# Attention with its maxima contracted over 64 rows, two heads stacked in rings of their own

### What is the reference?

```python
q = (x @ wq.T).reshape(B, S, num_heads, D)
k = (x @ wk.T).reshape(B, S, num_heads, D)
v = (x @ wv.T).reshape(B, S, num_heads, D)
scores = jnp.einsum('bqhd,bkhd->bhqk', q, k) * scale
probs = jax.nn.softmax(scores, axis=-1)
out = jnp.einsum('bhqk,bkhd->bqhd', probs, v).reshape(B, S, H)
return out @ wo.T
```

### Which lines change?

The pieces get operands of their own, `q_guard` and `k_guard`, two slots each. They hold eight of the nine pairs of parts (without the third part times the third), 64 rows to a head, and two heads are stacked in the 128 rows. `place` numbers the pieces so that consecutive ones belong to the two heads of such a stack, and the pieces of a unit are issued as two adjacent pairs. The scores keep all 128 rows and all nine pairs; their ring has three slots in place of four. The guards are loaded from the same scratch as the stacks, with 32 more transfers a quad, and the order of the loads is another.

```diff
-        RING = 4
+        RING, GUARDS = 3, 2
...
+        q_guard = sb("q_guard", [P, GUARDS, QUAD // 2, L], BF16)
+        k_guard = sb("k_guard", [P, GUARDS, QUAD // 2, L], BF16)
...
+        def place(n):
+
+            return n // (2 * QT * NB) * 2 + n % 2, n // (2 * NB) % QT, n // 2 % NB
...
+                def load_guards(i):
+
+                    if i:
+                        sp.wait_ge(guard_in, i * GUARDED)
+                    if i >= GUARDS:
+                        sp.wait_ge(mx_ready, i - GUARDS + 1)
+                    parts_landed(i)
+                    for t, guard in enumerate((q_guard, k_guard)):
+                        for x in range(3):
+                            for y in range(3):
+                                if x * y == 4:
+                                    continue
...
+                                    sp.dma_start(guard[r:r + HD, i % GUARDS], rows[par]).then_inc(guard_in, 16)
...
-                    if b < 2:
-                        load_stacks(b)
+                    if b < GUARDS:
+                        load_guards(b)
+                load_stacks(0)
                 load_shift(0)
-                for i in range(2, RING):
+                for i in range(1, RING):
                     load_stacks(i)
                 for dst, src in expert_loads:
                     sp.dma_start(dst, src).then_inc(expert_load, 16)
-                for i in range(NQUAD - RING):
-                    load_shift(i + 1)
-                    sp.wait_ge(pv_done, (i + 1) * NB)
-                    load_stacks(i + RING)
-                for i in range(NQUAD - RING + 1, NQUAD):
-                    load_shift(i)
+                load_guards(2)
+                load_shift(1)
+                for i in range(NQUAD):
+                    if i + 3 < NQUAD:
+                        load_guards(i + 3)
+                    if i + 2 < NQUAD:
+                        load_shift(i + 2)
+                    if i + RING < NQUAD:
+                        sp.wait_ge(pv_done, (i + 1) * NB)
+                        load_stacks(i + RING)
...
-                    h, q, half = n // (QT * NB), n // NB % QT, n % NB
-                    s = i % RING
-                    nc.tensor.matmul(next_slot(), q_stack[0:KM, s, h, q * P:(q + 1) * P],
-                                     k_stack[0:KM, s, h, half * HB:(half + 1) * HB],
+                    h, q, half = place(n)
+                    s, r = i % GUARDS, slice(h % 2 * KG, (h % 2 + 1) * KG)
+                    nc.tensor.matmul(next_slot(), q_guard[r, s, h // 2, q * P:(q + 1) * P],
+                                     k_guard[r, s, h // 2, half * HB:(half + 1) * HB],
                                      start=True, stop=True).then_inc(slot_filled, 1)
...
                     for pair in range(2):
                         if ahead[0] < NQUAD:
                             scores(*ahead, pair)
-                        if more:
-                            piece(ahead_i, first + pair)
+                        if more and pair == 0:
+                            piece(ahead_i, first)
+                            piece(ahead_i, first + 1)
```

More of the change, by code:

```diff
@@ L36 @@
 KM = 96
+KG = 64
 KX = P
@@ L723, in attention @@
         stack_in = sem("h_stack_in")
+        guard_in = sem("h_guard_in")
         slot_filled = sem("h_slot_filled")
@@ L740, in attention @@
         STACKED = 16 * 2 * PAIRS
+        GUARDED = 16 * 2 * 2 * (PAIRS - 1)
         with nc.Block() as block:
@@ L744, in _, with parts_landed @@
             def _(sp):
+                def parts_landed(i):
+                    for t in range(2):
+                        sp.wait_ge(parts_out[t], (i // PER + 1) * 48)
+                def load_guards(i):
[9 more added lines that the diff above has]
+                                    continue
+                                rows = scratch[i, t, x if t == 0 else y].rearrange("(n two d) t -> two d n t", two=2, d=HD)
+                                for par in range(2):
+                                    r = par * KG + (x * 3 + y) * HD
+                                    sp.dma_start(guard[r:r + HD, i % GUARDS], rows[par]).then_inc(guard_in, 16)
                 def load_stacks(i):
@@ L750, in load_stacks @@
                         sp.wait_ge(ring_set, (i + 1) * SET)
-                    for t in range(2):
-                        sp.wait_ge(parts_out[t], (i // PER + 1) * 48)
+                    parts_landed(i)
                     for t, stack in enumerate((q_stack, k_stack)):
@@ L927, in unit @@
                     if more and first == 0:
-                        pe.wait_ge(stack_in, (ahead_i + 1) * STACKED)
+                        pe.wait_ge(guard_in, (ahead_i + 1) * GUARDED)
                     if u == TOK1 and i:
@@ L937, in unit @@
                     if u + 1 == UNITS and i + 1 < NQUAD:
+                        pe.wait_ge(stack_in, (i + 2) * STACKED)
                         pe.wait_ge(shift_in, (i + 2) * 48)
@@ L955, in _ @@
                     if EARLY[b]:
-                        pe.wait_ge(stack_in, STACKED)
+                        pe.wait_ge(guard_in, GUARDED)
                     for n in range(sum(EARLY[:b]), sum(EARLY[:b + 1])):
@@ L966, in _ @@
                 pe.wait_ge(const, CONST)
-                pe.wait_ge(stack_in, 2 * STACKED)
+                pe.wait_ge(guard_in, 2 * GUARDED)
                 for n in range(LEAD * PACE):
                     piece(1, n)
+                pe.wait_ge(stack_in, STACKED)
                 pe.wait_ge(shift_in, 48)
@@ L1063, in pieces @@
                     for n in range(lo, hi):
-                        nc.vector.reduce_max(mpiece[:, i % 2, n:n + 1], next_slot(), AX).then_inc(slot_emptied, 1)
+                        h, q, half = place(n)
+                        col = (h * QT + q) * NB + half
+                        nc.vector.reduce_max(mpiece[:, i % 2, col:col + 1], next_slot(), AX).then_inc(slot_emptied, 1)
                 def row_maxima(i):
```

### What did one profiled run look like?

How to read it: one execution, slowest core, us unless ns; L and a number is a source line. 1 busy time by engine, 2 the same in 40 slices (tenths; PEclk the granted TensorE clock), 3 DMA queues, 4 the chain that set the end, 5 groups by cost and what they waited for, 6 DMA issues and landing times. The chain is left out here.

```text
span 2009.9 us, 20994 instructions
## 1 busy us (share of the span) xinstructions
PE 1708.7 (85%) x7504; PEld 714.8 (36%) x7504; DVE 1513.7 (75%) x2307; ACT 956.4 (48%) x1126; POOL 462.7 (23%) x239
## 2 busy tenths in 40 slices
PE   5687777787767635999999999999999789999997
PEld 2232332332322311233333333333332555555554
DVE  1889999999999465888888888888883445545455
ACT  3556347347343120366666666666668322222221
POOL 1556566555666444000000000000000100000000
PEclk9798898999889755799999999999999889999998
DMA  2000000000000022421111111111000000000000
GB/s 61 1 0 0 1 0 0 1 0 0 0 0 0 18 83 76 92 45 25 25 25 25 26 25 25 29 31 29 10 2 1 1 0 6 5 5 5 5 5 10
DMA packets 28674, 35.24 MB, mean 18 GB/s; under 512 B 6824, under 2 KB 14768, under 8 KB 28592
## 3 DMA queue, kind: packets, MB, share of 16 engines
q1 hardware_dynamic: 28592, 34.17, 8.0%
HBM read 25.37 MB, written 8.39 MB: 17 GB/s over the span
## 5 line engine op out<-in xcount | busy, mean ns | idle before, releaser
L1064 DVE TENSOR_REDUCE mpiece<-banks 128x1 f32<-128x512 f32 x1024 | 641.8, 682 | 90.1 <-PE banks L880 84.0
L1004 ACT ACTIVATE probs<-psS 128x1024 f32<-128x1024 f32 x512 | 496.2, 1021 | 274.3 <-PE psS L896 273.9
L880 PE MATMUL banks<-k_stack,q_stack 96*128 96x512 bf16 x1024 | 371.6, 401 | 23.1 <-DVE mpiece L1064 23.1
L326 POOL TENSOR_TENSOR state<-state,cbc 128x1024 f32<-128x1024 f32 x128 | 307.4, 2402 | 229.2 <-DVE state L644 228.4
L896 PE MATMUL psS<-q_stack,k_stack 128*128 128x512 bf16 x1024 | 305.6, 381 | 1.1 <-ACT probs L1004 0.8
L414 PE MATMUL psY<-state,ident 128*128 128x512 f32 x512 | 282.4, 635 | 1.5 <-POOL state L326 1.5
L906 PE MATMUL banks<-probs,vq 128*32 128x512 f32 x2048 | 273.3, 605 | 0.0
L401 PE MATMUL psB<-stack,sel 96*128 96x512 bf16 x256 | 107.8, 422 | 142.5 <-DVE state L644 139.7
L1358 ACT ACTIVATE gate<-psA 128x512 f32<-128x512 f32 x128 | 76.3, 597 | 284.2 <-PE psU L1328 284.2
L880 PEld LDWEIGHTS banks<-k_stack,q_stack 96*128 96x128 bf16 x1024 | 81.6, 97 | 330.1 <-DVE mpiece L1064 267.2
L1392 DVE TENSOR_TENSOR hT<-gate,psU 128x512 f32<-128x512 f32 x128 | 87.2, 687 | 141.6 <-ACT gate L1358 141.5
(11 more groups left out here) (172 smaller groups left out, 1532.2 us busy)
## 6 DMA issues: line engine op xcount, KB each, us to landing
q_stack<-scratch SPq DMA_DIRECT2D x144, 64.0 KB
k_stack<-scratch SPq DMA_DIRECT2D x144, 64.0 KB
scratch<-probs SPq DMA_DIRECT2D x24, 256.0 KB
out<-xs SPq DMA_DIRECT2D x8, 256.0 KB, 2.3
w<-in_w1T SPq DMA_DIRECT2D x1, 1024.0 KB, 11.3
w<-in_w3T SPq DMA_DIRECT2D x1, 1024.0 KB, 14.3
q_stack<-m_parts SPq DMA_DIRECT2D x48, 8.0 KB, 1.8
xs<-in_x SPq DMA_DIRECT2D x1, 512.0 KB
```

What stands on the lines that cost most here:

```text
L326: nc.gpsimd.tensor_tensor(state[:, j % STATES, :], state[:, j % STATES, :], cbc[:, n % 2, :], ALU.mult).then_inc(hc_ready, 1)
L880: nc.tensor.matmul(next_slot(), q_stack[0:KM, s, h, q * P:(q + 1) * P], k_stack[0:KM, s, h, half * HB:(half + 1) * HB], start=True, stop=T ...
L1004: nc.scalar.activation(probs[:, u % 2, pair, :], psS[:, pair, :], ACT.Exp, scale=SCALE).then_inc(exp_done, 1)
L1064: nc.vector.reduce_max(mpiece[:, i % 2, n:n + 1], next_slot(), AX).then_inc(slot_emptied, 1)
```

### How fast was the old version?

| | before |
|---|---|
| median of 3 runs | 2012.39 us (2012.09 to 2017.34) |
| the profiled execution | 2011.78 us, span 2009.9 us |
| TensorE busy in the span | 1708.7 us, 85% |
| VectorE busy in the span | 1513.7 us, 75% |
| ScalarE busy in the span | 956.4 us, 48% |
| from 1200 to 1300 us: TensorE, VectorE, ScalarE busy | 100.00, 88.75, 67.42 us |
| from 1200 to 1300 us: granted clock of TensorE | 1.00 |

### Faster or slower?

Slower: a run takes 1.8% more time than it did.

The changed kernel takes 2052.27 us (median of 4 runs, 2045.89 to 2053.84), against 2012.78 us of the kernel before on the same chip: 39.5 us more. The means of the runs stand in a ratio of 1.0185, with a 95% interval of 1.0172 to 1.0198. The profiled execution took 2052.03 us, with a span of 2050.1 us.

What follows compares the result with a forecast made beforehand. It took a loop through a late PSUM slot as the bound: 2.78 to 2.84 us plus 0.10 weight load and some 0.05 semaphore, 2.9 to 3.0 against 2.83. 235 units losing 0.10 give 24 us, so 2036 us, from 2000 to 2062.

Steps and rivals of the forecast that it cites:

- The loop sets the pace, and whether the 64-row halves overlap doesn't matter to it: In attention, product, maximum, second product, second score pair and values loop in 2.9 to 3.0 us, halves overlapping or not.
- A loss of 0.10 us a unit, 24 us: In attention, 235 units of four products lose about 0.10 us each, 24 us in all; slower had chance 0.65.
- A weight load of 0.10 us that starts only once the slot is free lengthens the loop: Behind the freed slot, the second product's weight load adds 0.10 us to a loop of 2.78 to 2.84 us.
- TensorE's own work falls to 2.6 us: In attention, paired products starting together save one product a unit, 0.22 us, leaving TensorE about 2.6 us.
- If the slot were free, VectorE would set the pace, at about 1965 us: In attention, VectorE's 2.48 us plus 0.15 would pace units, saving 0.2 us in 235, 47 us; faster had chance 0.2.
- The first loads may hold one quad up by a few us: At the start, the first loads move too and may delay one quad by a few us.

### Why was the prediction right in direction and short in size?

The main cause: the second piece of the pair that moved ahead of the second score pair waits for a PSUM slot that VectorE has not yet emptied, and the whole unit waits with it. With each maximum taken over 128 of its 512 columns and nothing changed on TensorE, the changed kernel fell from 2052 to 1974.4 us; with the same pair put behind the second score pair it fell to 1974.64 us. Both are below the kernel before (2014.35 us on that chip), so it is this wait that turns a gain into a loss. In the timeline a unit takes 2.71 us in the first of the two and 3.02 in the changed kernel, with the same products in the same order: the wait is 0.31 us, against the 2.83 us of a whole unit before.

- *The loop sets the pace, and whether the 64-row halves overlap doesn't matter to it.* The loop was right. It was forecast at 2.9 to 3.0 us a unit and is 3.02 in the trace: 0.43 from product to maximum, 0.74 to the second piece's weight load, 0.32 for that piece, 0.54 for the second score pair, 0.99 for the values. With only the order of the pieces changed in the kernel before, with no 64-row product at all, it was 2.93 and the kernel 2036.59 us, 22 us slower.
- *A loss of 0.10 us a unit, 24 us.* This is the step that failed, in size. It is right for the order alone; the changed kernel loses 0.19 us in a plain unit, 2.80 us a quad, and 39.5 us. The missing part is that TensorE pays for passing between 64-row and 128-row products: the waiting piece takes 0.32 us to the next product, where it takes 0.23 with 96 rows. The forecast had counted the halves as harmless, and its loop added up to 2.93 to 2.99 us, 0.10 to 0.16 above a unit before, of which it took the lower end. The Trainium skill, TensorEngine Tiling (Array Packing), Tiling Modes, Key Properties, says "Mode switching requires drain"; the 0.10 us or so at each passage here fits that, though no run shows the draining itself.
- *A weight load of 0.10 us that starts only once the slot is free lengthens the loop.* It does start only then, but did not lengthen it where all products have the same shape: with the order alone the next score pair started 0.23 us after that weight load began, little more than a product. This error and the 0.10 us for the change of shape, which the forecast did not count, nearly cancelled in the loop's sum, so that the sum came so close to 3.02 us is in part luck.
- *TensorE's own work falls to 2.6 us.* That depends on the order, and in the order of the change it falls to 2.71 us only, as the kernel with the short maxima shows. It is 2.61 us with the second pair next to the values, and 3.03 with one piece beside each score pair: that kernel, with 64 rows and the old order, has no late slot and took 2063.0 us, the slowest of all.
- *If the slot were free, VectorE would set the pace, at about 1965 us.* With the pair put behind the second score pair the kernel came near that time, 1974.64 us, but this was VectorE's pace in part only. A plain unit was 2.61 us of TensorE's products without a gap, while four maxima take 2.48; over 100 us TensorE was busy for 98.78 and VectorE for 95.75, and VectorE held TensorE up only in units with other work.
- *The first loads may hold one quad up by a few us.* TensorE waited once, 6.8 us, for the third quad's guards, but the scores had begun 10.4 us earlier (817.93 in place of 828.31 by ScalarE's first exponential), and at the end of the first quad 0.9 us was lost. So the size was right, and the wait is not what made the kernel slower: both kernels at 1974 us have it too, and longer (12.1 us with the pair put behind the second score pair, 17.1 with the short maxima). What they would take without it was not measured.

### What carries over to other kernels?

Before two products are put side by side, ask which buffer the second one needs and when that buffer comes free: what stood between them was covering a wait. Write the loop out from start to start of the rows (product, eviction, product behind the freed slot, what follows it); with few slots it, and not the busy time of either engine, can be the unit's time. Packing two products into the halves of the rows pays only where they are really issued together and few passages to full-height products lie around them, so group the products of each shape. Here the pair behind the values gained 0.12 us. The pair between two score pairs gained nothing even when it did not wait: the score pair ahead of it took 0.54 us and the pair 0.32, where a score pair ahead of a 96-row piece took 0.43 and two such pieces 0.44.

### What did the hardware show unexpectedly?

A passage between 64-row and 128-row bf16 products of 512 columns cost about 0.10 us of TensorE, at the full granted clock (1.00): a single 64-row piece took 0.32 us to the start of a score pair where a 96-row piece took 0.22, a score pair ahead of a piece 0.54 in place of 0.43, and four score products in a row 0.97 to the next piece. Two 64-row products issued together took 0.32 us in all, passage included, against 0.44 for two of 96 rows, so the gain of a pair was 0.12 us and not a whole product. At such a passage the weights of the score pair also began to load only with the pair itself (both at 1305.54 in the changed kernel), while before they loaded 0.22 us ahead of it (1304.23 and 1304.45). The late load alone does not make the price: a 96-row piece whose weights loaded late, behind the wait for its slot, still took only 0.23 us from there to the next start. What TensorE does in the 0.10 us is not shown.
